# Side tasks of an image pipeline at other slots of the turn, on three engines at once

**Profile.** How to read it: one execution, slowest core, us unless ns; L and a number is a source line. 1 busy time by engine, 2 the same in 40 slices (tenths; PEclk the granted TensorE clock), 3 DMA queues, 4 the chain that set the end, 5 groups by cost and what they waited for, 6 DMA issues and landing times.

```text
span 247.9 us, 5721 instructions; the slowest of 8 cores (243.0 to 247.9 us)
## 1 busy us (share of the span) xinstructions
PE 211.5 (85%) x2187; PEld 157.2 (63%) x2187; DVE 193.7 (78%) x367; ACT 159.5 (64%) x287; POOL 102.1 (41%) x164
## 2 busy tenths in 40 slices
PE   5688798775999799999897999889997888999881
PEld 1424475364857678778565778668776766877651
DVE  1035597799278979999958899999788999977962
ACT  2237633687769568986662799856778796866500
POOL 0000052868808370598081266592763182340000
PEclk9559999799799799999999999999999999999998
DMA  5980168975999430120699431205995000004003
GB/s 93 264 271 0 42 146 229 228 156 136 264 215 211 80 42 3 45 86 4 207 226 212 123 39 45 88 4 178 218 214 158 3 0 1 3 0 89 3 0 85
DMA packets 24763, 27.33 MB, mean 110 GB/s; under 512 B 14048, under 2 KB 19552, under 8 KB 24736
## 3 DMA queue, kind: packets, MB, share of 16 engines
q1 hardware_dynamic: 24128, 26.51, 44.7%
q10 hardware_dynamic: 608, 0.46, 0.8%
HBM read 17.78 MB, written 9.18 MB: 109 GB/s over the span
## 4 chain that ended last, share of the span: by engine, by line
PE 39%; DVE 22%; ACT 10%; issue 9%; DMA 6%; SPq 2%; POOL 1%; DVEq 0%; POOLq 0%; ACTq 0%
PE t_ps L666 6%; PE s_ps L655 6%; DMA qk_op<-qk_rows 5%; DVE smax L1289 5%; PE o_ps L677 3%; PE a_ps L555 3%; PE a_ps L633 3%; DVE prob L1298 3%; PE a_ps L594 3%; ACT probT L901 2%; PE s_ps L658 2%; DVE att_r L1321 2%; DVE qk_blocks L1232 2%; PE a_ps L701 2%; PE a_ps L581 2%
## 5 line engine op out<-in xcount | busy, mean ns | idle before, releaser
L895 ACT ACTIVATE prob<-prob 128x512 f32<-128x512 f32 x64 | 40.4, 631 | 30.1 <-DVE prob L1298 29.7
L666 PE MATMUL t_ps<-c_ident,prob 128*128 128x128 f32 x256 | 40.3, 281 | 10.2 <-ACT probT L901 10.0
L1289 DVE TENSOR_REDUCE smax<-s_ps 128x8 f32<-128x512 f32 x64 | 43.4, 678 | 7.0 <-PE s_ps L658 6.8
L1298 DVE TENSOR_TENSOR prob<-s_ps,smax 128x512 f32<-128x512 f32 x64 | 44.2, 691 | 2.2
L655 PE MATMUL s_ps<-c_ident,c_middle 128*128 128x128 f32 x256 | 41.9, 287 | 3.0 <-DMA qk_op<-qk_rows 2.8
L901 ACT ACTIVATE probT<-t_ps 128x512 f32<-128x512 f32 x64 | 37.7, 590 | 10.0 <-PE t_ps L666 9.5
L655 PEld LDWEIGHTS s_ps<-c_ident,c_middle 128*128 128x128 f32 x256 | 28.7, 146 | 12.4 <-issue 6.8
L666 PEld LDWEIGHTS t_ps<-c_ident,prob 128*128 128x128 f32 x256 | 27.6, 144 | 13.4 <-issue 7.2
L677 PE MATMUL o_ps<-probT,v_op 128*32 128x128 f32 x512 | 27.2, 284 | 0.3 <-ACT probT L901 0.3
L658 PE MATMUL s_ps<-qk_op 96*128 96x128 bf16 x256 | 25.3, 221 | 0.0
L658 PEld LDWEIGHTS s_ps<-qk_op 96*128 96x128 bf16 x256 | 20.2, 99 | 0.8
(11 more groups left out here) (152 smaller groups left out, 412.0 us busy)
## 6 DMA issues: line engine op xcount, KB each, us to landing
qk_op<-qk_rows SPq DMA_DIRECT2D x24, 256.0 KB, 9.2
qk_rows<-qk_blocks SPq DMA_DIRECT2D x9, 512.0 KB, 3.1
qk_op<-qk_rows SPq DMA_DIRECT2D x6, 512.0 KB, 7.8
out<-out_sb SPq DMA_DIRECT2D x8, 256.0 KB, 7.4
xin<-x SPq DMA_DIRECT2D x6, 256.0 KB, 8.0
qk_op<-qk_rows SPq DMA_DIRECT2D x8, 192.0 KB, 6.2
qk_rows<-qk_blocks SPq DMA_DIRECT2D x3, 384.0 KB, 5.4
c_last<-in_last SPq DMA_DIRECT2D x1, 913.0 KB, 11.9
```

Of the source, the lines that this page charges most:

```text
L666: last = nc.tensor.transpose(t_ps[:, r * P:(r + 1) * P], prob[:, u % RING, r * P:(r + 1) * P], cs["ident"][:, :])
L895: a(prob[:, u % RING, :], prob[:, u % RING, :], ACT.Exp).then_inc(sm["prob_ready"], 1)
L1289: st.did(v_.tensor_reduce(smax[:, u % 2, :], seg, AX.X, ALU.max))
L1298: v_.tensor_tensor(prob[:, u % RING, :].rearrange("p (a j) -> p a j", j=TOK), seg, smax[:, b, :].unsqueeze(2).to_broadcast([P, 2 * R, TOK] ...
```

**Starting point.**

| what | before |
|---|---|
| median of 3 runs | 249.85 us (248.73 to 250.65) |
| profiled execution, span of the slowest core (core 2) | 247.9 us (cores: 243.0 to 247.9) |
| TensorE busy | 211.5 us (85%) |
| VectorE busy | 193.7 us (78%) |
| ScalarE busy | 159.5 us (64%) |
| GpSimd busy | 102.1 us (41%) |
| 49 to 96 us (about the first turn): TensorE, VectorE busy | 40.13, 38.05 of 47 us |
| 96 to 142 us (second turn) | 42.61, 40.56 of 46 us |
| 142 to 190 us (third turn) | 43.65, 44.13 of 48 us |
| 190 to 232 us (fourth turn) | 38.32, 37.31 of 42 us |

**Computes.**

```python
x = x + conv(sign(gn(x)), sign(w))
y = gn(x)
x1 = local_mixer(y[..., :16])    # qkv, softmax(q k' + pos_emb) v in windows of 64 tokens
fre = rfft2(y[..., 16:])
amp, pha = abs(fre) * amp_w + amp_b, angle(fre) * pha_w + pha_b
x2 = abs(irfft2(amp * cos(pha) + 1j * amp * sin(pha)))
x = x + concat(x1, x2) @ proj_w.T + proj_b
```

**Change tried.** The lists of side tasks are reordered on TensorE, ScalarE and VectorE. A task gets another slot in some turns, another place within its slot, or both. The operations are the same, and GpSimd's order and the DMA queue's order are not touched. Slots for turns in which a task's image does not exist have no effect.

```diff
--- before.py
+++ after.py
@@ -745,31 +745,31 @@
             def turn(prev, cur, nxt, nx2):
                 first, side, last = {}, {}, {}
                 at = slots(cur)
-                run(side, 0, prev, lambda: inverse_ky(prev))
-                run(first, 1, cur, lambda: values(cur, 1))
-                run(last, 1, nxt, lambda: transpose_z(nxt))
-                run(first, at(4, 5, 5), nx2, lambda: transpose_in(nx2))
-                run(side, 5, nxt, lambda: dft_rows(nxt))
-                run(last, 5, nx2, lambda: mean(nx2))
+                run(side, at(1, 0, 0), prev, lambda: inverse_ky(prev))
+                run(side, 0, cur, lambda: values(cur, 1))
+                run(last, at(0, 0, 3), nxt, lambda: transpose_z(nxt))
+                run(first, at(4, 5, 8), nx2, lambda: transpose_in(nx2))
+                run(side, at(5, 5, 6), nxt, lambda: dft_rows(nxt))
+                run(side, at(5, 5, 15), nx2, lambda: mean(nx2))
                 if cur is None:
-                    run(side, 3, prev, lambda: output_rest(prev))
-                    run(side, 4, prev, lambda: warm(10))
-                    run(side, 6, prev, lambda: output_att(prev, 0))
-                    run(side, 7, prev, lambda: output_att(prev, 1))
+                    run(side, at(0, 5, 4), prev, lambda: output_rest(prev))
+                    run(side, at(4, 14, 5), prev, lambda: warm(10))
+                    run(side, at(13, 15, 10), prev, lambda: output_att(prev, 0))
+                    run(first, at(8, 14, 14), prev, lambda: output_att(prev, 1))
                 else:
-                    run(last, at(6, 6, 8), prev, lambda: output_rest(prev))
-                    run(last, at(7, 7, 8), prev, lambda: output_att(prev, 0))
-                    run(last, at(7, 7, 8), prev, lambda: output_att(prev, 1))
-                run(last, at(6, 7, 7), nx2, lambda: conv(nx2, 0))
-                run(last, at(6, 9, 9), nx2, lambda: conv(nx2, 1))
-                run(side, 8, nxt, lambda: dft_cols(nxt, 0))
-                run(last, 8, nxt, lambda: dft_cols(nxt, 1))
-                run(last, 10, nx2, lambda: mean_of_means(nx2))
-                run(side, at(11, 11, 12), cur, lambda: inverse_kx(cur, 0))
-                run(last, at(10, 12, 12), nx2, lambda: mean_of_squares(nx2))
+                    run(first, at(6, 6, 8), prev, lambda: output_rest(prev))
+                    run(side, at(9, 7, 8), prev, lambda: output_att(prev, 0))
+                    run(side, at(7, 7, 8), prev, lambda: output_att(prev, 1))
+                run(last, at(6, 7, 14), nx2, lambda: conv(nx2, 0))
+                run(last, at(6, 9, 6), nx2, lambda: conv(nx2, 1))
+                run(last, at(8, 8, 12), nxt, lambda: dft_cols(nxt, 0))
+                run(last, at(8, 8, 6), nxt, lambda: dft_cols(nxt, 1))
+                run(last, at(9, 10, 9), nx2, lambda: mean_of_means(nx2))
+                run(last, at(11, 10, 12), cur, lambda: inverse_kx(cur, 0))
+                run(side, 11, nx2, lambda: mean_of_squares(nx2))
                 run(last, at(12, 13, 14), cur, lambda: inverse_kx(cur, 1))
-                run(side, 15, nxt, lambda: values(nxt, 0))
-                run(side, 15, nx2, lambda: project_qk(nx2))
+                run(first, at(12, 15, 15), nxt, lambda: values(nxt, 0))
+                run(last, at(15, 15, 13), nx2, lambda: project_qk(nx2))
                 for u in range(CH):
                     for step in first.get(u, []):
                         step()
@@ -947,18 +947,18 @@
                 first, side, last = {}, {}, {}
                 at = slots(cur)
                 run(first, at(1, 0, 0), nxt, lambda: take_qk(nxt + 1))
-                run(first, at(1, 0, 0), nxt, lambda: first_part(nxt + 1))
+                run(first, at(1, 0, 2), nxt, lambda: first_part(nxt + 1))
                 run(last, 0, prev, lambda: take_x2(prev))
-                run(side, at(1, 4, 3), cur, lambda: take_values(cur, 1))
+                run(first, at(2, 4, 3), cur, lambda: take_values(cur, 1))
                 run(last, at(2, 0, 0), cur, lambda: angle(cur))
-                run(first, at(1, 2, 2), nxt, lambda: take_z(nxt))
-                run(first, 5, nx2, lambda: take_image(nx2))
-                run(first, 6, nxt, lambda: take_u(nxt))
-                run(first, 6, nx2, lambda: sign(nx2))
-                run(first, 8, cur, lambda: sines(cur))
-                run(first, 9, nxt, lambda: take_cosines(nxt))
-                run(side, at(11, 14, 14), nxt, lambda: amplitude(nxt))
-                run(side, 15, nxt, lambda: take_values(nxt, 0))
+                run(first, at(2, 4, 8), nxt, lambda: take_z(nxt))
+                run(first, at(5, 5, 0), nx2, lambda: take_image(nx2))
+                run(first, at(6, 5, 8), nxt, lambda: take_u(nxt))
+                run(first, at(6, 6, 10), nx2, lambda: sign(nx2))
+                run(first, at(9, 8, 8), cur, lambda: sines(cur))
+                run(first, at(9, 9, 8), nxt, lambda: take_cosines(nxt))
+                run(side, at(11, 14, 15), nxt, lambda: amplitude(nxt))
+                run(last, 15, nxt, lambda: take_values(nxt, 0))
                 for u in range(CH):
                     for step in first.get(u, []):
                         step()
@@ -1364,32 +1364,32 @@
                 first, side, last = {}, {}, {}
                 at = slots(cur)
                 run(side, 0, cur, lambda: invert(cur, 0))
-                run(last, at(2, 0, 0), cur, lambda: invert(cur, 1))
+                run(last, 0, cur, lambda: invert(cur, 1))
                 run(side, 0, prev, lambda: add_sums(prev, 0))
-                run(last, 0, prev, lambda: invert_sums(prev, 0, 0))
-                run(last, 0, prev, lambda: invert_sums(prev, 0, 1))
-                run(last, 1, prev, lambda: divide(prev, 0))
-                run(side, 4, prev, lambda: add_sums(prev, 1))
-                run(last, at(5, 5, 7), prev, lambda: divide(prev, 1))
-                run(side, at(5, 5, 6), prev, lambda: invert_sums(prev, 1, 0))
-                run(side, at(5, 5, 7), prev, lambda: invert_sums(prev, 1, 1))
-                run(first, at(3, 3, 3), nxt, lambda: blocks(nxt + 1, 0))
-                run(side, at(3, 6, 6), nxt, lambda: blocks(nxt + 1, 1))
-                run(last, at(3, 6, 6), nxt, lambda: blocks(nxt + 1, 2))
+                run(first, at(3, 1, 1), prev, lambda: invert_sums(prev, 0, 0))
+                run(first, 1, prev, lambda: invert_sums(prev, 0, 1))
+                run(last, at(4, 1, 2), prev, lambda: divide(prev, 0))
+                run(side, at(7, 5, 6), prev, lambda: add_sums(prev, 1))
+                run(last, at(0, 6, 7), prev, lambda: divide(prev, 1))
+                run(side, at(4, 5, 6), prev, lambda: invert_sums(prev, 1, 0))
+                run(side, at(0, 5, 7), prev, lambda: invert_sums(prev, 1, 1))
+                run(first, at(2, 2, 1), nxt, lambda: blocks(nxt + 1, 0))
+                run(side, at(5, 6, 5), nxt, lambda: blocks(nxt + 1, 1))
+                run(side, at(5, 6, 6), nxt, lambda: blocks(nxt + 1, 2))
                 run(last, 5, nx2, lambda: negative_mean(nx2))
-                run(side, 6, nx2, lambda: edges(nx2))
-                run(first, at(8, 8, 10), prev, lambda: finish(prev, 0))
-                run(side, at(8, 8, 12), prev, lambda: finish(prev, 1))
-                run(last, 8, nx2, lambda: residual(nx2, 0))
-                run(first, at(9, 10, 10), nx2, lambda: residual(nx2, 1))
-                run(last, at(9, 10, 10), nx2, lambda: gather_stats(nx2))
-                run(last, at(10, 9, 9), nxt, lambda: take_spectrum(nxt))
-                run(last, 10, nx2, lambda: deviation(nx2))
-                run(first, at(13, 11, 11), nxt, lambda: half_turns(nxt))
-                run(side, at(11, 14, 14), nx2, lambda: variance(nx2))
-                run(side, at(13, 14, 15), cur, lambda: take_p(cur, 0))
-                run(last, at(12, 14, 14), nx2, lambda: normalise(nx2))
-                run(last, at(13, 14, 15), cur, lambda: take_p(cur, 1))
+                run(last, at(6, 6, 3), nx2, lambda: edges(nx2))
+                run(first, at(12, 8, 10), prev, lambda: finish(prev, 0))
+                run(first, at(15, 9, 12), prev, lambda: finish(prev, 1))
+                run(side, at(8, 8, 5), nx2, lambda: residual(nx2, 0))
+                run(side, at(8, 10, 8), nx2, lambda: residual(nx2, 1))
+                run(last, at(9, 10, 15), nx2, lambda: gather_stats(nx2))
+                run(side, at(9, 9, 12), nxt, lambda: take_spectrum(nxt))
+                run(side, at(10, 11, 8), nx2, lambda: deviation(nx2))
+                run(first, at(12, 12, 3), nxt, lambda: half_turns(nxt))
+                run(side, at(11, 12, 8), nx2, lambda: variance(nx2))
+                run(last, at(13, 14, 15), cur, lambda: take_p(cur, 0))
+                run(side, at(12, 14, 11), nx2, lambda: normalise(nx2))
+                run(last, at(14, 14, 15), cur, lambda: take_p(cur, 1))
                 for u in range(CH):
```

**Estimate beforehand.** The prediction took VectorE and TensorE together to bound the kernel's middle, so only waits could go. Its terms -1.4, -1.0, -0.5 and 0 summed to -2.9 us, from 249.85 to about 247.0 us; range 243.5 to 250.8.

**Effect.** The kernel now needs 4.3% less time.

The changed kernel takes 238.86 us (median of 4 runs, 238.52 to 239.12) against 249.74 us in the same comparison: -10.9 us, ratio 0.9566 with a 95% interval of 0.9536 to 0.9597. The profiled execution has a span of 236.9 us on its slowest core (core 5; cores 233.5 to 236.9).

A forecast was written before the change was run, and what follows sets the result against it.

The forecast's parts named there:

- The same operations in another order can win only idle time: Middle of the kernel, 142 to 190 us: VectorE and TensorE nearly always busy, no work removed, so only waits can go.
- TensorE's wait for the deviation: First turn, 1.9 us wait: deviation earlier in its slot, its product one slot later; half taken, -1.0 us.
- VectorE's wait for scores in the first turn: First turn, 2.4 us wait: earlier inversions and statistics may save a fifth, -0.5 us.
- The wait for the fourth image's load: Between third and fourth images: first scores wait 1.4 us for a 12.40 us load; this should go, -1.4 us.
- the mechanism of the forecast: Late block parts go ahead of the division in slot 6, so the store before the load starts about 1.6 us earlier.
- The final turn: Last turn: order is the same on all three engines, so 0.
- The strongest way to the other side: First turn: later block parts delay second image's rows, scores wait some 3 us, about 252.5 us; slower by over 1%: 0.13.

**Why the prediction was wrong.**

The direction was right, the size was not: 247.0 us was forecast and 238.86 measured, outside the range. Step by step:

- **The main cause had no term.** The sum was made of waits in the first turn and between the third and fourth images. The second turn, the pass over the second image's 16 slots, was given nothing and no reason for it. It brought -5.62 us (53.05 to 47.43), more than half of what the turns gained and the main cause of the measured outcome. In it VectorE's residual addition stood ahead of slot 10's maximum and waited 1.91 us for a convolution, while the scores behind it were ready. This is the largest single move that was isolated: with that one addition moved in the kernel before, the second turn fell to 50.70 us and the kernel took 247.63 us beside 250.44; with it alone put back in the changed kernel, 242.01 us. With all of VectorE's lists the turn took 49.1 us, with two of TensorE's statistics products at their new places too 48.12, and with the rest of TensorE and ScalarE 47.43.
- **The Trainium skill has the rule at work there.** Its page "TensorE: Matmul & The Clock Gate", in "Architectural detail: the array is 16× 32×32, not 1× 128×128", says that VectorE and ScalarE take their queue strictly in order. The trace agrees: the scores were complete at 128.28 us and the maximum behind the waiting addition started at 131.90.
- **"The same operations in another order can win only idle time"** failed. VectorE's busy time in the second turn fell by 2.0 us (46.44 to 44.45), as the multiplications of the division went from 3.63 to 2.36 us and the normalisation from 1.63 to 1.08 us. By itself this paid little: with the moves of the division alone VectorE's busy time in the turn fell by 1.05 us, its idle time rose by 0.45 us (6.61 to 7.06), and the kernel's ratio was 0.997. With the addition moved, it paid: VectorE's other moves then took its busy time from 46.45 to 44.88 us at the same idle time (4.25 and 4.24 us), and the turn from 50.70 to 49.1 us. Which of these moves does it was not isolated.
- **TensorE's clock had no price.** After a wait of TensorE of 1.48 us in the second turn its granted clock fell to 1.2 GHz for a part of the turn on six of eight cores; they took about 1.2 us longer than the two others. Of the eight kernels measured here, in the four with the addition ahead of the maximum TensorE had this wait, and four to six of the eight cores lost the clock there; in the four with the addition behind it the wait was 0.3 us, and no core did.
- **TensorE's wait for the deviation, taken by half, -1.0 us:** the wait did go, but the size was too small and one of the two reasons was not needed. Slots 9 to 14 of the first turn went from 15.1 to 12.1 us, with the wait gone on all eight cores and with it the lower clock that seven of them had. The product's later place does it: with the lists of TensorE and ScalarE alone the wait is gone on all eight cores and these slots take 12.5 us, and with VectorE's earlier deviation alone it stays, 1.94 to 1.97 us. Part was given back in slots 0 to 9 (29.05 to 30.55 us, medians of the cores).
- **VectorE's wait for scores in the first turn, -0.5 us:** wrong. It grew from 2.4 to 4.9 us on the profiled cores, and in the median of the eight cores from 2.6 to 4.8. VectorE's own lists did it: with them alone it was 3.6 to 6.4 us (cores 0 to 3), with those of TensorE and ScalarE alone 1.2 to 3.2. The first turn as a whole lost 1.55 us, near the -1.5 us forecast for it, by another sum than the one given: that was luck.
- **The wait for the fourth image's load, -1.4 us:** the wait went, but its size was wrong. Before, a wait of 1.4 to 1.7 us for this load stood on three of the eight cores, whose third turn took 44.84 to 45.15 us against 44.2 on the five others, so it cost 0.6 to 0.9 us there and nothing on the rest. With only the division and the block parts moved, all eight cores took 44.2 us, as the mechanism of the forecast has it. On the core that the page showed the turn fell from 44.84 to 43.51 us, near the forecast by luck, since 0.7 us of that fell on the other cores too, which had no such wait; the median gained 0.7 us. One core's wait was taken for all of them, and at its full length.
- **The fourth turn had no term either** and brought -2.4 us. VectorE's lists alone gave 0.2 there and the other engines' 0.6. Beyond VectorE's lists the gain lies in slots 1, 3 to 5 and 9; which moves make it was not isolated and stays open.
- **The final turn, 0:** right, 19.87 us both times. **The strongest way to the other side**, rows of the second image landing late, at some 3 us: it did not come, the step from the first turn's last maximum to the second turn's first took 2.03 us before and 1.71 after. (Its 252.5 us does not quite add up: 3 us on 249.85 is 252.9.)

**What to carry to other kernels.**

Where several engines run fixed lists, look in every turn for a task that waits at the head of a slot while the work behind it has its data: the line to find is an idle time ahead of a side task (here 1.91 us ahead of an addition, with a maximum of 0.68 us behind it), and the cure that worked here was to put it behind that step. Then count what starves after it, the clock of TensorE included, and not only the wait itself. Read a wait on all cores before giving it a price. And do not judge moves by one engine's list alone: here two halves saved 2.9 and 4.9 us by themselves and 10.9 together.

**What was not expected of the hardware.**

VectorE's operations with the same shape differ widely by what GpSimd does. One multiplication of the division took 411 to 1558 ns in the kernel before. In its second turn two of them took 2.03 us while GpSimd worked, and in the changed kernel 0.76 us with GpSimd idle. The timelines of VectorE and GpSimd, before on core 2 and then after on core 5:

```profile
113.26 1.33 POOL L1092 TENSOR_TENSOR arg<-arg,sq 128x544 f32<-128x544 f32 x1
113.72 2.03 DVE L1331 TENSOR_TENSOR att<-att_u,sums_of 128x256 f32<-128x256 f32 x2
114.55 0.92 POOL L1038 TENSOR_TENSOR z_diff<-zs 128x256 f32<-128x256 f32 x1
```

```profile
112.47 0.29 POOL L1044 TENSOR_TENSOR z<-z_diff 128x16 f32<-128x16 f32 x1
...
113.48 0.76 DVE L1331 TENSOR_TENSOR att<-att_u,sums_of 128x256 f32<-128x256 f32 x2
```

The Trainium skill, page "SBUF — State Buffer", section "Who interferes with whom", says that a VectorE instruction with two inputs in SBUF contends with a GpSimd instruction that reads SBUF, and calls the port pair that the two share an exclusive lock. The trace agrees that they contend: the two multiplications run over the end of GpSimd's 1.33 us subtraction and over the whole of the next one.

In the kernel with VectorE's lists alone a wait of TensorE of about 2 us (1.97 us for the deviation) was followed by a fall to half the clock, and 16 products took 2.08 us instead of 1.16. Cores of the same execution differed in it: in the kernel before all eight had such a wait (1.94 to 1.95 us) in slots 9 to 14 of the first turn. Core 6 kept its clock there (granted clock 1.00 from 78 to 88 us) and took 14.16 us, six cores with one stretch at the lower clock (0.83) took about 15.1, and core 0, with a longer one (0.70), 16.57. Why one core keeps its clock and another does not stays open.
